# Adding the row bias to a slab in sixteen GpSimd operations of 128x128 instead of four of 128x512

### What is the reference?

```python
x_n = group_norm(x)                              # per time step and group
inp = einsum('tbnd,de->tbne', x_n, W_lif) + b_lif
def step(mem, i_t):                              # over the 32 time steps
    mem = mem + (i_t - mem) / 2.0
    sp = (mem - 1.0 > 0)                         # spike, forward value
    return mem * (1.0 - sp), sp
g = x_n * (1.0 - sp_seq)
out = x + einsum('tbnd,dp->tbnp', g, W_rec) + b_rec
```

### Which lines change?

The steps from 4 on, the loop among them, call a new function that covers each row of 128x512 in four operations of 128x128; the semaphore is incremented by the last of the four. Slabs 0 to 4 keep `add_bias`.

```diff
+            def add_bias_in_parts(b, q, j):
+
+                if j == 0:
+                    pool.wait_ge(nat_loaded[q % SLOTS], nat_count(b, q))
+                for n in range(4):
+                    cols = slice(n * P, (n + 1) * P)
+                    rows = nat_ring[q % SLOTS][:, j, cols]
+                    done = nc.gpsimd.tensor_tensor(rows, rows, b_rec_bc[:, cols], ALU.add)
+                done.then_inc(residual_ready, 1)
+
             def step(b, q):
                 if spreads_pair(b, q) or is_step(b, q, 4):
                     scales(b, q + 2)
                 if has(b, q, 1):
                     for j in range(TPP):
-                        add_bias(b, q + 1, j)
+                        add_bias_in_parts(b, q + 1, j)
```

### What did one profiled run look like?

How to read it: one execution, slowest core, us unless ns; L and a number is a source line. 1 busy time by engine, 2 the same in 40 slices (tenths; PEclk the granted TensorE clock), 3 DMA queues, 4 the chain that set the end, 5 groups by cost and what they waited for, 6 DMA issues and landing times.

```text
span 2808.0 us, 37670 instructions
## 1 busy us (share of the span) xinstructions
PE 2801.3 (100%) x12361; PEld 2316.5 (82%) x12361; DVE 2282.8 (81%) x2342; ACT 1448.2 (52%) x1922; POOL 901.0 (32%) x664
## 2 busy tenths in 40 slices
PE   9999999999999999999999999999999999999999
PEld 7888888888888888888888888888888888888887
DVE  8978888888888887888888887888788887888885
ACT  6655555545554555545554555455554555555541
POOL 4423313323233232331332323323233232331331
PEclk9999999999999999999999999999999999999999
DMA  9676676556666666666665666666656666566641
GB/s 230 186 166 141 148 160 154 144 141 158 153 154 140 154 153 160 140 142 161 153 151 140 157 153 157 140 148 156 156 146 140 161 151 155 140 148 160 156 127 62
DMA packets 447852, 424.44 MB, mean 151 GB/s; under 512 B 31952, under 2 KB 315600, under 8 KB 447824
## 3 DMA queue, kind: packets, MB, share of 16 engines
q1 hardware_dynamic: 447792, 424.08, 64.8%
q10 hardware_dynamic: 32, 0.00, 0.0%
HBM read 289.67 MB, written 134.34 MB: 151 GB/s over the span
## 4 chain that ended last, share of the span: by engine, by line
PE 98%; DVE 1%; issue 0%; ACT 0%; POOL 0%; ACTq 0%; DVEq 0%; POOLq 0%
PE r_ps L1044 16%; PE r_ps L1046 16%; PE r_ps L1045 16%; PE y_ps L916 16%; PE y_ps L918 16%; PE y_ps L917 16%; DVE state L759 0%; DVE xT L714 0%; ACT xT L415 0%; DVE xT_ps L691 0%; DVE nat_ring L765 0%; DVE state L743 0%; PE y_ps L930 0%; ACT unused L471 0%; PE y_ps L935 0%
## 5 line engine op out<-in xcount | busy, mean ns | idle before, releaser
L361 POOL TENSOR_TENSOR nat_ring<-nat_ring,b_rec_bc 128x512 f32<-128x512 f32 x512 | 830.3, 1658 | 4.0 <-DMA nat_ring<-in_x_dram 4.0
L1044 PE MATMUL r_ps<-wr,gated 128*128 128x512 f32 x2036 | 792.5, 389 | 0.1
L1045 PE MATMUL r_ps<-wr,gated 128*128 128x512 f32 x2036 | 792.1, 389 | 0.0
L1046 PE MATMUL r_ps<-wr,gated 128*128 128x512 f32 x2036 | 792.0, 389 | 0.0
L916 PE MATMUL y_ps<-xT,wl 128*128 128x512 f32 x2028 | 789.5, 389 | 0.1
L917 PE MATMUL y_ps<-xT,wl 128*128 128x512 f32 x2028 | 788.9, 389 | 0.0
L918 PE MATMUL y_ps<-xT,wl 128*128 128x512 f32 x2028 | 788.9, 389 | 0.0
L415 ACT ACTIVATE xT<-xT_ps 128x1024 fp32r<-128x1024 f32 x248 | 255.2, 1029 | 905.7 <-DVE xT_ps L691 905.7
L748 DVE SCALAR_TENSOR_TENSOR gated<-state,xT 128x1024 fp32r<-128x1024 f32 x512 | 659.3, 1288 | 17.4
L346 POOL TENSOR_TENSOR rstd<-var_eps,minus_half 128x2 f32<-128x2 f32 (+1 forms) x67 | 46.8, 699 | 1828.1 <-ACT unused_stat L462 1765.4
L743 DVE TENSOR_TENSOR state<-y_ps,state 128x512 f32<-128x512 f32 x510 | 347.5, 682 | 307.0 <-PE y_ps L918 306.8
(11 more groups left out here) (112 smaller groups left out, 1106.9 us busy)
## 6 DMA issues: line engine op xcount, KB each, us to landing
blk_ring<-in_x_dram SPq DMA_DIRECT2D x508, 256.0 KB, 5.9
nat_ring<-in_x_dram SPq DMA_DIRECT2D x127, 1024.0 KB, 8.8
out_dram<-nat_ring SPq DMA_DIRECT2D x127, 1024.0 KB, 4.4
sums_all<-sums_dram SPq DMA_DIRECT2D x60, 128.0 KB, 5.2
squares_all<-squares_dram SPq DMA_DIRECT2D x60, 128.0 KB, 5.4
blk_ring<-in_L_conv_tr_mx_dram SPq DMA_DIRECT2D x8, 256.0 KB, 7.3
nat_ring<-in_L_conv_tr_mx_dram SPq DMA_DIRECT2D x8, 256.0 KB, 9.2
nat_ring<-in_x_dram SPq DMA_DIRECT2D x4, 256.0 KB, 3.6
```

Source lines behind the costliest of these rows:

```text
L361: nc.gpsimd.tensor_tensor(rows, rows, b_rec_bc[:], ALU.add).then_inc(residual_ready, 1)
L1044: nc.tensor.matmul(r_bank(b, q, j), lo[:, k, cols], wr[:, 0, k, :], start=k == 0, stop=False)
L1045: nc.tensor.matmul(r_bank(b, q, j), hi[:, k, cols], wr[:, 1, k, :], start=False, stop=False)
L1046: last = nc.tensor.matmul(r_bank(b, q, j), hi[:, k, cols], wr[:, 0, k, :], start=False, stop=k == C - 1)
```

### What were the times without the change?

| what | value |
|---|---|
| profiled execution, its own time | 2809.69 us |
| its span in the profile | 2808.0 us |
| chain of waits that ended last | TensorE 98%, VectorE 1% |
| TensorE's waits on other engines, all listed | 1.4 + 0.5 + 0.4 + 0.4 + 0.4 us |
| VectorE busy | 2282.8 us (81%) |
| ScalarE busy | 1448.2 us (52%) |
| GpSimd busy | 901.0 us (32%) |
| granted TensorE clock | 1.0 |

### What did the forecast say?

The prediction took TensorE to bound the kernel from end to end, busy for 2801.3 of 2808.0 us, with GpSimd's extra work off that path. Its sum was 2810.6 + 0, so 2810.6 us, range 2808.5 to 2815.

### Faster or slower?

About level: a run takes 0.29% more time than it did.

The kernel became slightly slower. The median of seven runs is 2819.20 us (2813.95 to 2821.57) against 2810.58 us before (2809.19 to 2811.12, seven runs): ratio 1.0029, 95% interval 1.002 to 1.0039. The profiled execution took 2817.58 us, its span 2815.9 us. The new function stands ten lines above the code that follows, so the gate is now L758, the reset L769, the state update L753, the output L775, the low part of the next slab's input L724, and the small add L370.

What follows compares the result with a forecast made beforehand.

Steps and rivals of the forecast that it cites:

- That TensorE bounds the kernel and the adds lie off its path: Whole kernel: TensorE busy 2801.3 of 2808.0 us; GpSimd's adds, done one step before VectorE reads them, never reach the end.
- The price of a small add: GpSimd, slabs 5 to 127: at most 1.1 us per add, likelier 0.5 us, or 8 us per slab of 21.9 us.
- That shorter operations hold VectorE up for less: VectorE's SBUF operations beside the adds: longer GpSimd bursts meet more of them, but shorter adds may delay each for less.
- That half a microsecond per slab is absorbed by VectorE's slack: VectorE, each slab: it waits 2.4 us for TensorE's products before one line, so half a microsecond more costs nothing.
- The way to be slower that was named: Gates TensorE is about to read: longer bursts stretch them, 0.25 us in 123 slabs, 30 us, or 2841 us; slower 0.12.

### Why was the prediction wrong?

The forecast was no change, 2810.6 us in a range up to 2815; the first seven runs have a median of 2819.20 us.

**The main cause.** In two bursts of small adds GpSimd kept one gate of VectorE out until the burst was over. In the last burst, where the adds of slabs 125 to 127 follow each other without a break, the gate took 9.56 us instead of 1.23, TensorE waited 4.1 us for what stands behind it and then ran at half its clock for 6.8 us. In an early burst, near 135 us, a gate took 6.10 us in four of the five traces that have small adds there back to back, which costs 2.6 to 2.9 us. Against the trace of before, the matmuls of the changed kernel fell 7.5 us behind across the late gate in one trace, 2.9 and 7.2 us across the two gates in another, and less than 0.1 us in the slabs between. With the last three slabs alone in sixteen adds, six of ten runs took 2815.5 to 2818.0 us and four were as before. With a wait that leaves one gap of 0.08 us in the last burst, the late gate took 2.88 us and the kernel 2813.15 us. With such a wait after every four adds and all the small adds in place, it took 2809.94 us, as before the change.

**That TensorE bounds the kernel and the adds lie off its path** was right. It was busy for 2803.5 of 2815.9 us, and GpSimd's 238 us more cost nothing by themselves.

**The price of a small add** was well sized: 0.5 us each or 8 us per slab was estimated, 8.4 us per slab was measured (0.568 us in the mean of one record), and GpSimd's 1139 us lie near the 1100 named.

**That shorter operations hold VectorE up for less** was right for most operations and wrong for the few that counted. Resets fell from 1498 to 1292 ns in the mean, VectorE's whole busy time by 5 us. But the longest gate went from 1.89 to 9.56 us. The step needs, without saying so, that a waiting operation goes next when the add in progress ends. In the records of before that holds each time: 190 gates and resets started during an add, and none waited for a second one. With small adds 33 of 251 were passed over at least once, all of them gates: thirty by four adds and one by twenty, which was the rest of their burst, and two by one add.

**That half a microsecond per slab is absorbed by VectorE's slack** is the step that failed: a mean delay was set against a mean slack of 2.4 us per slab. Means did hold for the thirty gates of 2.9 us, none of which stopped TensorE. One delay of 8.3 us in one place did: half of it, 4.1 us, came through as TensorE's wait, and the lower clock behind it cost nearly as much again.

**The way to be slower that was named**, 0.25 us in each of 123 slabs, had the right operation, the gate, and the wrong form. The loss lies in one or two places, and an execution can have either: with the last three slabs alone in sixteen adds the runs fell into two groups some 7 us apart, which suits the spread of nearly 8 us among the first seven.

The Trainium skill, "SBUF — State Buffer", section "SBUF: two separate sides", says that a VectorE operation with two inputs in SBUF and a GpSimd operation that reads SBUF exclude each other for a whole instruction, and that the one that starts first holds the ports. The traces agree for a single add: the 128x512 add beside a gate stretched from 1.29 to 2.28 us, and gates waited for the add in progress. That one instruction waited through twenty others, which had all started after it, is read from the traces alone.

**What stays open:** what decides at a handover whether the gate or the next small add goes first. With the change, 121 of the 251 gates and resets that met an add came in its last 0.2 us, and before it none of 190 did, so small adds bring many more such meetings. But most of these got in at once, and the early gate that was kept out came 0.04 us after an add had started. No run moved that arrival alone. Nor is it known why none of the 65 resets that met an add was passed over. And no run tried a size between 128x128 and 128x512.

### What carries over to other kernels?

When an operation of an engine off the critical path is cut into pieces that follow each other without a gap, ask not only what the pieces cost, but how long an operation of the other engine can be kept out: up to the whole unbroken burst, not one piece. Look for the longest burst, and for the place with the least reserve behind it, rather than at means; a wait on the engine's own earlier piece is a cheap way to open a gap, and here it gave the whole loss back. When a trace differs by a few microseconds out of thousands, read the waits of the engine that bounds the kernel first, and the longest single duration of each group (least/median/longest) next: the mean of 512 gates hid a gate of 9.56 us.

### What did the runs show of the hardware?

- VectorE operations that read two SBUF tiles can be passed over by one GpSimd add after another: 20 small adds in a row (9.55 to 9.56 us in three traces), 11 (6.10 us in four), four (2.9 us, thirty times in one trace). With the change 31 of the 33 gates that were passed over at all stayed out until their burst ended. With 128x512 adds none of 190 operations was passed over.
- A gap of 0.08 us between two adds was enough to let the waiting gate in.
- After a stop of 4.1 us the granted clock of TensorE was 0.50 for 6.8 us in two traces of the changed kernel, which cost 3.7 us in one of them, nearly as much as the stop; after a stop of 4.0 us, with the change in the last three slabs alone, it was 0.50 for 3.4 us. After the early stop, of 0.9 and 1.3 us, it stayed at 1.00.
